# Value products in pairs of units, a fourth probability buffer, and shared remainder tiles in a decoder block

## The diff under test

The value products of two units are issued together in every second step (units u - 4 and u - 3 in even step u, from step 4), where before one unit was issued in each step from step 3. The probabilities have four buffers where they had three, and the exponential waits for the unit four before it. The remainder tiles rest_cq, rest_m and rest_cm no longer have memory of their own: the first lies in rest_q, the others in rest_k; five waits on VectorE keep a remainder from being written before GpSimd has read the one before it in that memory. The scratch output of the squares, sq_junk, becomes bf16. It is the whole diff:

```diff
--- before.py
+++ after.py
@@ -155,21 +155,22 @@
         parts["ck"] = sa("parts_ck", [128, 3, TC], BF16)
         parts["m"] = parts["cm"] = sa("parts_m", [H, 3, T], BF16)
         place = {n: (2, 1, 0) if n in ("k", "ck") else (0, 1, 2) for n in parts}
-        rest = {n: sa(f"rest_{n}", [128, T]) for n in ("q", "k", "cq")}
+        rest = {n: sa(f"rest_{n}", [128, T]) for n in ("q", "k")}
+        rest["cq"] = rest["q"]
         rest["ck"] = sa("rest_ck", [128, TC])
-        rest["m"] = rest["cm"] = sa("rest_m", [H, T])
+        rest["m"] = rest["cm"] = rest["k"][0:H, :]
 
 
         qs, cqs = pair("qs", [KM, HG, T], BF16), pair("cqs", [KM, HG, T], BF16)
         ks, cks = pair("ks", [KM, H, T], BF16), pair("cks", [KM, H, TC], BF16)
         negm = {n: sa(f"negm_{n}", [128, NS, 2, HG]) for n in ("m", "cm")}
-        probs = [sa(f"probs{i}", [128, T]) for i in range(3)]
+        probs = [sa(f"probs{i}", [128, T]) for i in range(4)]
 
         oT = dict.fromkeys("sc", sa("oT", [128, NS, T]))
         rden = {n: sa(f"rden_{n}", [128, NS, H]) for n in ("s", "c")}
         on = dict.fromkeys("sc", sa("on", [128, NS, H, DH]))
         onT = dict.fromkeys("sc", sa("onT", [128, T]))
-        sq_junk = sa("sq_junk", [128, NS, D])
+        sq_junk = sa("sq_junk", [128, NS, D], BF16)
         ss, ssc, rn = sa("ss", [128, NS]), sa("ssc", [128, NS]), sa("rn", [128, NS])
         graw, gs = sa("graw", [128, NS, E]), sa("gs", [128, NS, E])
         top_v = sa("top_v", [128, NS, 8])
@@ -566,9 +567,9 @@
                         e = u - LEAD
                         if on_(b) and 0 <= e < UNITS:
                             act.wait_ge(st_f[n].sem, st_f[n].val(b, e + 1))
-                            if e >= 3:
-                                act.wait_ge(pv_ok[n].sem, pv_ok[n].val(b, e - 2))
-                            nc.scalar.activation(probs[e % 3][0:rows], sc_a[e % 2][0:rows], ACT.Exp, scale=scale)\
+                            if e >= 4:
+                                act.wait_ge(pv_ok[n].sem, pv_ok[n].val(b, e - 3))
+                            nc.scalar.activation(probs[e % 4][0:rows], sc_a[e % 2][0:rows], ACT.Exp, scale=scale)\
                                 .then_inc(exp_ok[n].sem, 1)
                             if e % 4 == 3 and e > 4:
                                 out_T(n, b, e // 4 - 1)
@@ -839,6 +840,7 @@
                         if u == 6 and on_(t - 4):
                             rows(t - 4)
                         if u == 7 and on_(t - 2):
+                            wait_block(dve, part3["k"], t + 1)
                             remainder("cm", t - 2)
                         if u == 8 and on_(t - 3):
                             wait_block(dve, x3_st, t - 4)
@@ -848,12 +850,15 @@
                         if u == 10 and on_(t - 4):
                             weigh(t - 4)
                         if u == 11 and on_(t + 2):
+                            wait_block(dve, part3["cq"], t - 1)
                             remainder("q", t + 2)
                         if u == 12 and on_(t):
                             remainder("ck", t, bk_c)
                         if u == 13 and on_(t - 3):
                             shift("3", t - 3)
                         if u == 14 and on_(t + 2):
+                            wait_block(dve, part3["cm"], t - 2)
+                            wait_block(dve, part3["m"], t)
                             remainder("k", t + 2)
                             second("k", t + 2)
                         if u == 16 and on_(t - 4):
@@ -863,6 +868,7 @@
                         if u < NS and on_(t):
                             divide("s", t, u)
                         if u == 7 and on_(t + 1):
+                            wait_block(dve, part3["k"], t + 2)
                             remainder("m", t + 1)
                         if u == 8 and on_(t):
                             wait_block(dve, x2res_ok, t - 1)
@@ -879,6 +885,7 @@
                         if u == 16 and on_(t - 3):
                             choose(t - 3)
                         if u == 18 and on_(t):
+                            wait_block(dve, part3["q"], t + 2)
                             remainder("cq", t, bq_c)
 
                     maxima("m", t + 1, S, in_x)
@@ -1007,7 +1014,7 @@
                     for c in range(4):
                         i = nc.tensor.matmul(pv[s % 2][32 * c:32 * c + VW, (u % 4) * S:(u % 4 + 1) * S],
                                              va[:, s, HG * g + 4 * half + c, :],
-                                             probs[u % 3][:, c * S:(c + 1) * S], start=True, stop=True)
+                                             probs[u % 4][:, c * S:(c + 1) * S], start=True, stop=True)
                     i.then_inc(pv_ok[n].sem, 1)
 
                 def beside(attn, maxi, between):
@@ -1020,7 +1027,8 @@
                             n, b, qst, kst, va, cols, bias, last = attn
                             if LEAD <= u < UNITS + LEAD:
                                 shifted(n, b, u - LEAD, qst, kst, cols, bias)
-                            if u >= LEAD + 2:
+                            if u >= LEAD + 2 and u % 2 == 0:
+                                values(n, b, u - LEAD - 3, va, last)
                                 values(n, b, u - LEAD - 2, va, last)
                         between(u)
```

## What the kernel has to compute

```python
def reference(x, ctx, mask, ...):
    x = x + self_attention(layernorm(x), Wq, Wk, Wv, Wff, bff)     # softmax(q k^T / sqrt(128)) v, 16 heads
    x = x + cross_attention(layernorm(x), ctx, ctx, mask, ...)     # masked softmax(q k^T / sqrt(8)) v
    y = layernorm(x)
    gate = l2norm(y @ Wp.T) @ l2norm(sim).T / temperature
    top_v, top_i = top_k(gate, 2)
    comb = sum(one_hot(top_i, 8) * softmax(top_v)[..., None], axis=-2)
    h = gelu(einsum('bsd,edf->ebsf', y, W1) + b1)
    return x + einsum('ebsd,bse->bsd', einsum('ebsf,efd->ebsd', h, W2) + b2, comb)
```

## The kernel as it stood

| | |
|---|---|
| median of three runs | 1272.8 us (1271.0 to 1275.72) |
| profiled execution | 1271.58 us, span 1269.9 us |
| TensorE matmul busy | 1084.2 us, 85% of the span |
| TensorE weight load busy | 782.0 us, 62% |
| VectorE busy | 886.2 us, 70% |
| ScalarE busy | 848.4 us, 67% |
| GpSimd busy | 535.1 us, 42% |
| value products (L1008) | 4096 instructions, 214.0 us busy |

### Its profile

One profiled execution on the slowest core, in us unless ns is written; L12 is line 12 of the kernel. 1 busy time (PEld: TensorE's weight loads), 2 busy tenths in 40 slices (PEclk: granted clock), 3 DMA queues, 4 the chain that ended last, 5 costly groups with the idle time before them and its releaser, 6 DMA issues. The chain is left out here.

```text
span 1269.9 us, 32462 instructions
## 1 busy us (share of the span) xinstructions
PE 1084.2 (85%) x11795; PEld 782.0 (62%) x11795; DVE 886.2 (70%) x2617; ACT 848.4 (67%) x1729; POOL 535.1 (42%) x518
## 2 busy tenths in 40 slices
PE   2577899999999999999999999978716999999950
PEld 1345566677676667766776776645404888888740
DVE  2644657687787787787877866664365888888846
ACT  1145567777777787777777767754415999999840
POOL 4302323244444444344444434342350666666660
PEclk9867899999999999999999999998857999999985
DMA  4327484464454544634644541320064232232219
GB/s 96 85 59 161 119 176 94 105 166 100 119 142 109 135 106 118 162 95 113 163 103 119 140 103 55 100 68 28 29 223 186 80 85 79 81 82 80 71 37 374
DMA packets 119326, 144.24 MB, mean 114 GB/s; under 512 B 33944, under 2 KB 98360, under 8 KB 114240
## 3 DMA queue, kind: packets, MB, share of 16 engines
q1 hardware_dynamic: 107824, 120.37, 37.2%
q0 software_dynamic: 9168, 17.21, 4.4%
q10 hardware_dynamic: 2176, 4.59, 1.0%
HBM read 88.42 MB, written 55.36 MB: 113 GB/s over the span
## 5 line engine op out<-in xcount | busy, mean ns | idle before, releaser
L571 ACT ACTIVATE probs<-sc_a 77x512 f32<-77x512 f32 (+1 forms) x512 | 301.3, 591 | 154.9 <-PE sc_a L993 77.2
L1008 PE MATMUL pv<-probs,big 128*32 128x128 f32 x4096 | 214.0, 287 | 2.7 <-ACT probs L571 0.6
L720 DVE TENSOR_REDUCE negm_m<-sc_m 128x4 f32<-128x512 f32 x256 | 174.8, 685 | 54.3 <-PE sc_m L972 52.8
L1281 POOL DMA_INDIRECT y_d<-yo,row x156 | 161.4, 1034 | 120.4 <-issue 79.2
L720 DVE TENSOR_REDUCE negm_cm<-sc_m 128x4 f32<-128x308 f32 x256 | 119.7, 473 | 125.1 <-PE sc_m L977 103.2
L449 POOL DMA_INDIRECT xs_d<-xrow,slot_i x128 | 127.4, 996 | 154.4 <-PE sc_a L993 131.0
L1008 PEld LDWEIGHTS pv<-probs,big 128*32 128x32 f32 x4096 | 83.0, 108 | 98.3 <-issue 54.5
L1376 DVE TENSOR_TENSOR gl<-g,gh 128x512 fp32r<-128x512 f32 x156 | 107.4, 689 | 36.4 <-ACT g L1325 20.3
L972 PE MATMUL sc_m<-ks,qs 96*128 96x128 bf16 x1024 | 106.4, 232 | 29.5 <-DMA ks<-stk_k 13.8
L972 PEld LDWEIGHTS sc_m<-ks,qs 96*128 96x128 bf16 x1024 | 75.3, 103 | 76.0 <-issue 57.7
L988 PE MATMUL sc_a<-cqs,cks 102*77 102x128 bf16 x1024 | 101.0, 221 | 6.0 <-DMA cqs<-cmscr 6.0
(11 more groups left out here) (198 smaller groups left out, 2498.4 us busy)
## 6 DMA issues: line engine op xcount, KB each, us to landing
xg<-xs_d SPq DMA_DIRECT2D x39, 260.0 KB
stk_q<-parts_q SPq DMA_DIRECT2D x16, 384.0 KB, 2.5
stk_k<-parts_k SPq DMA_DIRECT2D x16, 384.0 KB
qs<-stk_q SPq DMA_DIRECT2D x16, 384.0 KB
ks<-stk_k SPq DMA_DIRECT2D x32, 192.0 KB
stk_cq<-parts_cq SPq DMA_DIRECT2D x16, 384.0 KB, 2.9
cqs<-stk_cq SPq DMA_DIRECT2D x16, 384.0 KB, 5.5
xin<-x_dram SPq DMA_DIRECT2D x16, 256.0 KB
```

The lines of the kernel that those rows point to most:

```text
L571: nc.scalar.activation(probs[e % 3][0:rows], sc_a[e % 2][0:rows], ACT.Exp, scale=scale)\
L720: nc.vector.tensor_reduce(out=negm[n][:, s, g, 4 * half:4 * half + 4], in_=sc_m[u % 2][:, 0:4 * cols].rearrange("p (j k) -> p j k", j=4), ...
L1008: i = nc.tensor.matmul(pv[s % 2][32 * c:32 * c + VW, (u % 4) * S:(u % 4 + 1) * S], va[:, s, HG * g + 4 * half + c, :], probs[u % 3][:, c * ...
L1281: nc.gpsimd.indirect_dma_start(out=y12_d, in_=yo[par][:, c, :], in_offset=None, bounds_check=2 * B * S - 1, oob_is_err=False, out_offset=b ...
```

## A guess before measuring

The prediction took TensorE as the bound where the change acts: 224 x 0.22 = 49 us saved, two thirds counted, 33 us, new remainder waits at zero, giving 1240 us, range 1222 to 1262.

## On the chip

Change in run time: -3.2%.

| | before | after |
|---|---|---|
| median | 1273.35 us (1271.0 to 1275.72, 4 runs, one more than above) | 1230.24 us (1226.75 to 1232.17, 4 runs) |
| ratio | | 0.9677, 95% interval 0.9651 to 0.9702 |
| span of the profiled execution | 1269.9 us | 1225.0 us |
| TensorE matmul busy | 1084.2 us (85%) | 1032.7 us (84%) |
| VectorE busy | 886.2 us (70%) | 884.2 us (72%) |

The account below looks back on a forecast made before the run.

Parts of the forecast that it names:

- The bound: Where the change acts, TensorE bounds: busy 157.9 of 160 us between 400 and 560 us, VectorE 125.7, ScalarE 119.1.
- The price of a stretch: On TensorE, a lone value unit costs 0.09 us entry and 0.13 us exit; pairing saves 0.22 us per pair.
- The sum: Sixteen blocks, two passes, seven pairs each: 224 x 0.22 = 49 us on TensorE's queue, two thirds counted, 33 us.
- The third that it took off: Part of 49 us not returning: TensorE waits for VectorE's maxima, ScalarE stopping short odd steps, pipeline fill and expert stage.
- wrong exclusion: The fill of the pipeline was said to gain nothing, as was the expert stage; no separate size given.
- The waits that were to eat the gain: TensorE already waits for VectorE's maxima in first steps (0.18 us); ScalarE will stop short odd steps in places.
- The fourth buffer: The fourth probability buffer covers the later release after pairing; no size of its own.
- The remainder tiles: New waits for shared remainders ask for parts several microseconds old, on an engine busy 69.9 of 160 us: zero.
- The other side: Bursty TensorE, late scores, two score buffers, a remainder wait blocking VectorE: some 1280 us; slower overall given 0.05.

## Review

### Why the prediction was right in its cause, and short in its size

The main cause is shown. TensorE, which bounds the attention stage, pays about 0.09 us to go into a stretch of 32-column value products, 0.14 us to come out of it, and where transposes stand behind it 0.05 us more in them; the change merges such stretches, 462 into 238. With one unit in each step put back, and all the rest of the change kept, there were 462 stretches again, and the kernel took 1275.6 us against 1230.2 changed and 1273.4 before. With the two units of each pair still in the same step, but the shifted scores between them, there were 462 too, and it took 1279.3 us, 49 us more than the changed kernel, as much as 224 stretches at 0.22 us. So it is the standing together that counts, and not the step in which the units are issued, nor the buffers alone.

- **The bound.** The prediction took TensorE for the bound because it was busy 157.9 of 160 us. It was right: TensorE's busy time fell by 51.5 us and the time by 43.
- **The price of a stretch.** It was put at 0.09 us in and 0.13 us out, 0.22 us for each merged pair. After the change the shifted scores take 0.32 us ahead of value products and 0.23 ahead of other work that does not wait, and a pair takes 0.57 us to the next product, two units of 0.22 and 0.14 over, close to the forecast. Left out was that some groups behind a lone unit take longer too (four transposes 0.49 us, against 0.44 without value products ahead of them). A product of 32 columns of weights and four moving columns, put 192 times into the odd steps, cost 37 us; the same with 128 columns of weights 23 us. The way in was 0.32 against 0.22 us in these two, so it comes with the narrow product; the way out was not told apart by them, and 23 us of the 37 came with the wide product as well. The Trainium skill names such a cost on its page TensorEngine Tiling (Array Packing), under Key Properties: "Mode switching requires drain: Changing tiling mode (not just tile) drains the TensorE". The trace agrees, with 0.09 us into the narrow products and 0.14 us out of them; that the gaps are a drain no run here shows by itself.
- **The sum.** 224 pairs at 0.22 us are 49 us, of which the prediction kept two thirds, 33 us. The third that it took off, 16 us, is the term that was mis-sized: 43 us came, so 6 us were lost. Part of it was a wrong exclusion, since the fill of the pipeline was said to gain nothing. Up to the first score load of the full pipeline (203.0 us before, 194.4 after) 28 stretches were merged, 6 us at 0.22, and 7.3 us were won from the first value product on. Behind the full pipeline, where attention runs out, 42 were merged, 9 us at 0.22, and 8.3 us were won up to the first product over the experts. The expert stage gained nothing, as was said (310.3 and 311.1 us).
- **The waits that were to eat the gain.** They came, and took about a quarter in the full pipeline. An iteration took 47.2 us in place of 49.8: 2.6 us less, where 14 pairs promise 3.1 and the shorter groups behind them another 0.4. The missing 0.9 us stands for the most part in TensorE's waits for VectorE's remainders, at the start and near the end of the first pass (7.7 us between 300 and 700 us, against 1.0 before, 0.8 us more in each iteration). They do not come from the sharing of the remainder tiles. With the pairs and with tiles of their own they are there too (10.4 us), with the sharing but one unit in each step they are not (0.4 us), and with the sharing and parted pairs in every second step they are there (6.1 us): they go with the uneven steps. ScalarE, which the prediction named as well, hardly stopped TensorE: none of the matmuls' waits between 300 and 700 us names it, and the weight loads waited 3.9 us for it.
- **The fourth buffer.** The prediction let it cover the later release of a buffer and gave it no price of its own. That holds, but it is worth a number: with pairs and three buffers the kernel took 1247.7 us (everything else as before) or 1246.1 us (everything else as changed), so 16 to 18 of the 43 us hang on it. With three, exponentials wait 54.2 us for value products between 300 and 700 us, and no such wait is listed with four. Without the pairs the buffer gains nothing (1275.6 us).
- **The remainder tiles.** Sharing them was put at zero, and with three buffers and pairs 1246.1 against 1247.7 us, with and without sharing, is zero within what can be told (the diff adds six waits, in five places). What the sharing gives is memory, presumably for the fourth buffer; no run tests whether the buffer would fit without it.
- **The other side.** A bursty TensorE, with long and short steps at 79% and 74% use of the neighbours, was the strongest case for 1280 us. The steps did become uneven, but what was lost to waits stayed at the 0.9 us of an iteration above; that the two score buffers carried the rest is argued, not shown.

### What to carry to other kernels

Look in the timeline at the starts of neighbouring groups on TensorE, not at its busy share: a group that makes its neighbours start later than its own flow explains, and that stands in many short stretches, is worth gathering into fewer and longer ones. Doing so keeps operands alive longer, so count the buffers with it; here the same reordering gave 25 us with three buffers and 43 with four. Here the merged stretches paid in the fill and at the end of attention as they did in the full pipeline (70 of the 224 gave 15.6 us), so do not leave such stretches out of the sum without reading them.

### What was not expected of the hardware

- A product with nearly no work is not nearly free on a busy TensorE. Two fp32 instructions with four moving columns cost 0.19 us (32 columns of weights) and 0.12 us (128 columns) of the kernel's time, where a whole value unit of eight instructions flows in 0.22 us.
- Eight fp32 instructions with 32 columns of weights, which write four groups of 32 partitions, flow in 0.22 us, while eight with 128 columns (the projection behind self-attention, 509.63 to 510.52 us in the trace after) take 0.89 us. That is a quarter, as if the four groups ran side by side; alone between other work the unit takes twice its flow, with 0.09 us in and 0.14 us out. The Trainium skill has this on TensorEngine Tiling (Array Packing), under Overview, Theoretical Speedup, as a gain of up to four; the trace agrees, with 0.22 against 0.89 us.
